# One pair of tables of sums instead of two in the mixture of a two-layer decoder

**Profile.** How to read it: one execution, slowest core, us unless ns; L and a number is a source line. 1 busy time by engine, 2 the same in 40 slices (tenths; PEclk the granted TensorE clock), 3 DMA queues, 4 the chain that set the end, 5 groups by cost and what they waited for, 6 DMA issues and landing times. The chain is left out here.

```text
span 2340.3 us, 40623 instructions
## 1 busy us (share of the span) xinstructions
PE 2155.1 (92%) x14955; PEld 1567.2 (67%) x14955; DVE 1318.2 (56%) x2409; ACT 928.4 (40%) x1673; POOL 989.1 (42%) x858
## 2 busy tenths in 40 slices
PE   7989999788999998889999999698989999989998
PEld 7668877577888887533333333287767777769997
DVE  4753677738787877443333332587852666653333
ACT  2422322345454553236666665125542333232220
POOL 2524565546566664216666665365532111012220
PEclk9999999899999999989999999899999999989999
DMA  3011000121121110656666878620021001001110
GB/s 129 34 59 58 28 28 11 68 72 55 59 64 50 64 46 19 231 183 168 144 143 147 239 204 278 182 93 23 2 77 45 28 28 41 1 28 54 54 54 32
DMA packets 56928, 194.41 MB, mean 83 GB/s; under 512 B 8244, under 2 KB 8500, under 8 KB 49844
## 3 DMA queue, kind: packets, MB, share of 16 engines
q1 hardware_dynamic: 36676, 147.45, 18.1%
q0 software_dynamic: 17280, 38.94, 8.5%
q10 hardware_dynamic: 2784, 5.51, 0.7%
HBM read 158.71 MB, written 33.16 MB: 82 GB/s over the span
## 5 line engine op out<-in xcount | busy, mean ns | idle before, releaser
L2442 PE MATMUL bank<-m_ring,m_bT 128*64 x576 | 266.8, 606 | 3.4 <-DMA m_ring<-in_m_w 3.4
L2444 PE MATMUL bank<-m_upper,m_bT 128*64 128x512 f32 x576 | 266.8, 607 | 0.0
L2365 DVE SCALAR_TENSOR_TENSOR m_prod<-bank,m_slot_rows,m_silu 64x256 f32<-64x256 f32 x144 | 69.6, 483 | 275.6 <-ACT m_silu L2116 273.0
L2442 PEld LDWEIGHTS bank<-m_ring,m_bT 128*64 128x64 f32 x576 | 74.0, 138 | 142.4 <-issue 142.4
L2088 POOL DMA_INDIRECT m_sum<-m_yb,m_idx x72 | 102.8, 1428 | 139.6 <-DVE m_yb L2376 114.2
L1080 ACT ACTIVATE y_att_p_rows<-bank,y_att_n_top 112x375 f32<-112x375 f32 x128 | 71.6, 572 | 184.8 <-DVE y_att_n_top L1126 184.8
L2170 ACT ACTIVATE m_upper<-m_ring 128x1024 f32 x144 | 143.6, 1047 | 3.2 <-issue 2.8
L2470 PE MATMUL bank<-m_ring,m_aT 128*64 x288 | 137.0, 598 | 0.7 <-DVE m_aT L2382 0.7
L2472 PE MATMUL bank<-m_upper,m_aT 128*64 128x512 f32 x288 | 137.0, 599 | 0.0
L333 PE MATMUL bank<-f_lead_hi,f_w_hi 128*128 128x448 f32 x288 | 111.3, 386 | 14.6 <-DVE f_q L1717 4.5
L2656 POOL TENSOR_TENSOR z_w_lo<-z_raw,z_w_hi 128x1024 fp32r<-128x1024 f32 x21 | 50.3, 2396 | 154.8 <-ACT z_w_hi L2682 154.8
(11 more groups left out here) (488 smaller groups left out, 6214.1 us busy)
## 6 DMA issues: line engine op xcount, KB each, us to landing
m_ring<-in_m_w SPq DMA_DIRECT2D x32, 1536.0 KB, 8.0
f_lead_raw<-in_f_wq SPq DMA_DIRECT2D x64, 256.0 KB, 2.6
z_raw<-in_z_w SPq DMA_DIRECT2D x7, 1536.0 KB, 6.4
f_att_wo_raw<-in_f_wo SPq DMA_DIRECT2D x16, 512.0 KB, 4.2
m_sum<-m_slot_rows SPq DMA_DIRECT2D x4, 2048.0 KB, 18.1
x_c_raw<-in_ctxT SPq DMA_DIRECT2D x8, 752.0 KB, 10.5
y_c_raw<-in_ctxT SPq DMA_DIRECT2D x8, 752.0 KB, 9.7
a_raw<-in_a_wqk SPq DMA_DIRECT2D x8, 256.0 KB, 3.0
```

The costliest lines, as they stand in the source:

```text
L2442: pe.matmul(ps_gu[u % 2][0:HP, :], bT[:, n % 2, k, 0:HP], ring[:, bass.ds(slot + at, D)], start=(k == 0), stop=(k == KC - 1))
L2444: o = pe.matmul(ps_gu[u % 2][HP:P, :], bT[:, n % 2, k, HP:P], upper[:, n % 2, at:at + D], start=(k == 0), stop=(k == KC - 1))
```

**Starting point.**

- time, median of 3 runs: 2331.93 us (2330.93 to 2334.31)
- the profiled execution, its own time: 2342.04 us
- its span in the profile: 2340.3 us
- PE busy: 2155.1 us (92%)
- DVE busy: 1318.2 us (56%)
- ACT busy: 928.4 us (40%)
- POOL busy: 989.1 us (42%)

**Task.**

```python
# h: normed tokens (896 x 512); Wg, Wu: 32 x 512 x 256; Wd: 32 x 256 x 512
score = sigmoid(h @ Wr)
chosen = the 8 largest of score + expert_bias, per token
share = score[chosen] / sum(score[chosen])
routed[t] = sum over the 8 chosen e of share[t, e] * ((silu(h[t] @ Wg[e]) * (h[t] @ Wu[e])) @ Wd[e])
shared[t] = (silu(h[t] @ Wsg) * (h[t] @ Wsu)) @ Wsd
x = x + routed + shared          # then the second layer: attention, cross-attention, feed-forward
```

**Modification.** All 72 blocks are scattered into the first pair of tables, in order: a scatter of a block waits for the one of the block just before it. The second pair is dropped, and with it two of the four DMAs that zero the tables, the two loads of the second pair into SBUF (`load_odd`), and 14 additions of VectorE (`add_odd`), as well as the waits for them.

```diff
--- before.py
+++ after.py
-TAIL = 10
...
-        summed = [sem(f"summed{i}") for i in range(4)]
-        odd_in, odd_first, odd_done = map(sem, ("odd_in", "odd_first", "odd"))
+        summed = [sem(f"summed{i}") for i in range(2)]
...
-        def sums_of(n):
-
-            return n % 2 if n < NBLK - TAIL else 0
-
-        def pairs_in(at, n):
-
-            return sum(sums_of(m) == at for m in range(n))
-
         def load_even(e, i, into, arrived):
-            e.wait_ge(summed[i], 16 * pairs_in(0, NBLK))
+            e.wait_ge(summed[i], 16 * NBLK)
             for h in range(LOADS):
...
-            for i in range(4):
+            for i in range(2):
                 sp.dma_start(sums_dram[i].rearrange("(a p) d -> p a d", p=P),
                              zero[:, 0:D].unsqueeze(1).broadcast_to([P, TROWS // P, D])).then_inc(sums_set, 16)
...
             sp.wait_ge(ring_in, 16 * E_MOE)
-            sp.wait_ge(odd_done, NT)
+            sp.wait_ge(x_done, NT)
             load_even(sp, 0, y, early_in)
...
             def scatter(n):
                 pool.wait_ge(yb_done, n + 1)
-                at = sums_of(n)
-                for i, places in ((2 * at, idx[0:HP, n:n + 1]), (2 * at + 1, upper_idx[:, n:n + 1])):
-                    if pairs_in(at, n):
-                        pool.wait_ge(summed[i], 16 * pairs_in(at, n))
+                for i, places in enumerate((idx[0:HP, n:n + 1], upper_idx[:, n:n + 1])):
+                    if n:
+                        pool.wait_ge(summed[i], 16 * n)
                     pool.indirect_dma_start(sums_dram[i][:, :], bass.IndirectOffsetOnAxis(ap=places, axis=0),
-                                            yb[halves[i % 2], n % 2, :], None, compute_op=ALU.add).then_inc(summed[i], 16)
+                                            yb[halves[i], n % 2, :], None, compute_op=ALU.add).then_inc(summed[i], 16)
...
-            pool.wait_ge(sums_set, 64)
+            pool.wait_ge(sums_set, 32)
...
-            def load_odd():
-                act.wait_ge(x_done, NT)
-                for i, into in ((2, y), (3, x2)):
-                    act.wait_ge(summed[i], 16 * pairs_in(1, NBLK))
-                    act.dma_start(into[:, :, :], sums_dram[i][0:T, :].rearrange("(b s) d -> s b d", b=NT)).then_inc(odd_in, 16)
...
-                if n == NBLK - TAIL + 2:
-                    load_odd()
...
-            act.wait_ge(odd_done, NT)
+            act.wait_ge(x_done, NT)
             load_even(act, 1, x2, late_in)
...
                 dve.wait_ge(x_done, b + 1)
-                if b >= FRONT:
-                    dve.wait_ge(odd_done, b + 1)
                 dve.tensor_tensor(x[:, b, :], ps_d[u % 2][:, :], x[:, b, :], ALU.add).then_inc(add_done, 1)
...
             def collect_y(n):
                 dve.wait_ge(dn_done, FRONT + n + 1)
                 if n >= 2:
-                    at = sums_of(n - 2)
-                    dve.wait_ge(summed[2 * at], 16 * pairs_in(at, n - 1))
-                    dve.wait_ge(summed[2 * at + 1], 16 * pairs_in(at, n - 1))
+                    for i in range(2):
+                        dve.wait_ge(summed[i], 16 * (n - 1))
                 dve.tensor_copy(yb[:, n % 2, :], ps_d[(FRONT + n) % 2][:, :]).then_inc(yb_done, 1)
...
-            def add_odd(b):
-                dve.wait_ge(odd_in, 32)
-                dve.wait_ge(x_done, NT)
-                if b < FRONT:
-                    dve.wait_ge(add_done, b + 1)
-                dve.tensor_tensor(x[:, b, :], x[:, b, :], y[:, b, :], ALU.add).then_inc(odd_first, 1)
-                dve.wait_ge(odd_first, b + 1)
-                dve.tensor_tensor(x[:, b, :], x[:, b, :], x2[:, b, :], ALU.add).then_inc(odd_done, 1)
-
             for n in range(NBLK):
                 prod_block(n)
                 if n:
                     collect_y(n - 1)
                 collect_block(n)
-                if n >= NBLK - 3:
-                    for b in range(3 * (n - NBLK + 3), min(3 * (n - NBLK + 3) + 3, NT)):
-                        add_odd(b)
...
-        m_sums = [nc.dram_tensor(f"m_sum{i}", (TROWS, D), F32).ap() for i in range(4)]
+        m_sums = [nc.dram_tensor(f"m_sum{i}", (TROWS, D), F32).ap() for i in range(2)]
```

**Predicted.** The prediction took TensorE to set the pace, 6.11 us a block, while the blocks run. It counted nothing for the earlier blocks, additions and zeroings: 2331.9 - 5.5, about 2326.5 us, range 2319 to 2340 us.

**Effect.** Change in run time: +0.55%.

The changed kernel takes 2342.47 us in the median against 2328.80 us of the kernel before in the same series: a ratio of 1.0055 (95% interval 1.0041 to 1.0068), about 13 us slower. The profiled execution of the kernel before (2342.04 us) was itself 13 us above this median and that of the changed kernel (2347.20 us) 5 us above its own, so the two spans differ by 5.1 us only (2345.4 against 2340.3 us); the stretch that the change touches is therefore read by itself.

The account below looks back on a forecast made before the run.

Parts of the forecast that it names:

- the length of a round: Lower scatters up to 1434 us: median landing 4.7 us plus about 0.7 us gives about 5.4 us, under the 6.11 pace.
- Isolated late landings: Blocks up to 1434 us: each costs GpSimd a microsecond or two, which next rounds give back; the pace stays.
- The gain in the last rounds: Last eight rounds, from 1434.32 us: without the second pair's loads they lose 3 to 4 us instead of 9.3.
- The other side: 22 rounds, 1300 to 1434 us: 7.5 us each under dense loads, 31 us less the gain, about 2357; slower: chance 0.21.

**Why the prediction was wrong.**

**The main cause.** The changed kernel is slower because each scatter now waits for the landing of the one just before it, and each load of an expert's weights (1.5 MB) makes one landing late. In the changed kernel 22 of the first 63 rounds from one block's scatter to the next took over 7 us, in the kernel before one; TensorE's own pace is 6.11 us for a block. Over all 71 rounds there were 27 weight loads and 27 rounds over 7 us, each begun by the first scatter after the start of a load. With the weight loads cut from 3072 to 128 columns the same single chain ran at 6.1 us a round and the kernel took 2315.74 us (0.9942 of the kernel before); with the weight loads whole but two chains by turns, the second pair never loaded, it took 2317.03 us (0.9961). One chain and whole weight loads together are slow: 2342.47 us (1.0055).

**The step that failed: the length of a round.** The prediction took the median landing of a lower scatter where weights load densely, 4.7 us, added 0.7 us, and had a round of 5.4 us, under the pace of 6.11; so it put the cost of the chain in the blocks up to 1434 us at nothing. The measured lag there was 14.63 us. A median hides that the landings are of two kinds. The kernel before already showed their spread in the row on its scatters, of both halves, between 1200 and 1434 us:

```profile
DMA to landing us min/median/max: 3.4/4.5/10.2
```

The median of 4.7 us came from ten lower scatters after 1300 us whose landing the profile has. Three with no weight load beside them landed in 3.5 to 4.1 us; of seven with one beside them, four took 3.8 to 5.6 us and three 7.5 to 8.1. In the changed kernel rounds with a gather in them are 4.75 us at the shortest, which is GpSimd's own work, and 7 to 10.7 us where a load falls on a scatter. Between blocks 39 and 63 they averaged 161.93 / 24 = 6.75 us, not 5.4 and not 6.11.

**Isolated late landings are given back.** That part held as far as it went: over blocks 0 to 39, with nine weight loads and nine slow rounds in seven places, the changed kernel lost only 1.7 us, since quick rounds of 4.75 to 5.9 us followed. It was wrong to take all of the blocks up to 1434 us as such. From block 39 on the loads come closer together, 13 of 24 rounds are slow, and the lag grows from 1.55 to 14.63 us. A quick round gives back GpSimd's lag only; a time in which TensorE has stood still is lost, for at 6.11 us a block TensorE is busy without a break (100.00 of 100.00 us between 1100 and 1200 us in the kernel before).

**The gain in the last rounds had the size forecast, in part by luck.** The prediction said that the last eight rounds, which lost 9.3 us in the kernel before, would lose 3 to 4 us without the two loads of the second pair, the rest being due to the weight loads. They took 52.74 us, 3.9 over the pace of 48.9: five slow rounds of 7.5 to 8.7 us, and three of 4.4 us after the last weights had come. But the slow rounds hardly became shorter: 7.9 us in the mean against 8.3 in the kernel before, which had six of them. One fewer fell behind block 63 because that block itself came 14.63 us later and the last weight load only 3.2 (1478.8 against 1475.6 us). With the single chain and the second pair still loaded and added, the last eight rounds took 56.25 us, with five rounds over 7 us as well, so leaving these out was worth 3.5 us there. For the whole kernel it was worth about 10 us (1.0055 against 1.0100); why it was more than the 3.5 is not shown.

**The other side was named, but held too unlikely.** The prediction's way to a slower kernel was rounds of 7.5 us under dense weight loads, at 31 us less the gain. That is what happened, at a smaller size: with all blocks in one pair and the second pair still zeroed, loaded and added, the kernel took 2352.63 us, 1.0100 of the kernel before (1.0074 to 1.0127), so the chain cost about 23 us; without the second pair 13 us of loss were left. Between blocks 39 and 63 the rounds averaged 6.75 us and not 7.5, as quick rounds stood between those over 7 us. The slow rounds that this rested on stood in the trace before: when the second pair's loads had landed (the later one 28.8 us after its issue at 1434.4 us), the next two rounds from 1468.67 us on still took 7.75 and 7.47 us, with no bulk load but the weights beside them. The prediction counted such rounds for the last blocks only and not for the stretch ahead of them, where the same loads ran.

**How the lag reaches TensorE.** In two ways. GpSimd issues a gather behind a scatter that waits, so that the rows of a later block come late; and VectorE may not overwrite one of the two result buffers until its scatter has landed. The change raised TensorE's waits for gathered rows from 7.6 to 20.9 us at its matmuls and from 14.5 to 39.9 us at the operand loads ahead of them. With the gathers issued one block earlier they fell to 1.7 and 2.6 us, VectorE's wait for a landing rose from 13.5 to 91.7 us, and the kernel took 2336.41 us (1.0019, interval 0.9998 to 1.0040), so about 8 us came back. Whether deeper result buffers as well would hide the whole lag was not tried.

**Why separate queues did not keep the two apart.** The weights are issued by SyncE and the scatters by GpSimd, on queues of their own, and still the scatter after the start of a load at 1206.06 us in the changed kernel began a round of 9.19 us. The Trainium skill, page "DMA: Bandwidth & Descriptors", section "Issuing engines are not separate DMA queues", says that DMAs of different issuing engines run on the same 16 DMA engines and interleave with each other. The trace agrees that queues of their own do not keep the two apart: the light weight loads alone took the slow rounds from 27 to none. Whether the scatters lose their time at the DMA engines or at the memory no run here tells.

**What to carry to other kernels.**

A chain of dependent transfers is priced by its landings under the traffic of its own stretch, and by how many late ones follow each other, not by their median: where the pace is 6.11 us, a median landing of 4.7 us says little if a third of the rounds take 7 to 10. Two chains by turns give each landing two blocks of time, which here hid nearly every late one (one round of 71 over 7 us); before such a pair is dropped, the part of the trace that already runs on one chain should be read with the traffic that is still there taken as the cause. Issuing earlier what stands behind the wait moved most of it elsewhere here, and gave back about 8 of 22 us, as the chain itself stayed slower than the pace.

**What the runs showed of the hardware that was not expected.**

An accumulating scatter of 64 rows of 2 KB into DRAM landed in 3.5 to 4.5 us when no weights loaded (six lower scatters of the kernel before, between 1200 and 1434 us), and in 6.6 to 8.1 us in seven of that stretch that a load overlapped. For scatters that all go into one table the profile has no landings; with no weights beside them the last three rounds of the changed kernel took 4.3 to 4.4 us, landing, waiting and issue together.

A load of 1.5 MB, 6.8 to 9.7 us long, held up the scatter that was issued right after its start, nearly until the load itself had landed: in 24 of 27 cases in the changed kernel the next scatter followed 0.9 to 1.6 us after the load's landing. One load cost one slow round. Where two loads followed each other without a gap, two rounds in a row were slow (8.21 and 7.99 us, begun by blocks 31 and 32, with loads issued at 1236.6 and 1244.8 us). Not every scatter that a load overlaps is held up: five of the lower scatters of the kernel before, between 1200 and 1434 us, landed in 3.6 to 5.6 us beside one.
